# Transformer with gated experts on eight cores: projections of a group before its first transposition, the folded gate's copy sooner, biases added by TensorE products

**Trace summary.** One profiled execution on the slowest core, in us unless ns is written; L12 is line 12 of the kernel. 1 busy time (PEld: TensorE's weight loads), 2 busy tenths in 40 slices (PEclk: granted clock), 3 DMA queues, 4 the chain that ended last, 5 costly groups with the idle time before them and its releaser, 6 DMA issues.

```text
span 158.9 us, 4836 instructions; the slowest of 8 cores (157.6 to 159.0 us)
## 1 busy us (share of the span) xinstructions
PE 138.1 (87%) x1938; PEld 98.0 (62%) x1938; DVE 115.3 (73%) x261; ACT 99.6 (63%) x206; POOL 52.7 (33%) x72
## 2 busy tenths in 40 slices
PE   7799994999899889999998869869994998779982
PEld 5566844955556556477765458659994466247752
DVE  0687767466999999978789999775598443354494
ACT  3125395049797887987939858398480458556370
POOL 1557006994024361291256200463611021022000
PEclk9999997559999999999999999999999699999999
DMA  4999997700070721704400000000000000000000
GB/s 111 115 344 287 355 304 267 278 5 6 0 264 4 176 92 28 240 6 88 182 4 2 4 4 0 4 0 4 4 0 0 2 4 0 0 0 0 0 4 17
DMA packets 3917, 12.75 MB, mean 80 GB/s; under 512 B 692, under 2 KB 1208, under 8 KB 3640
## 3 DMA queue, kind: packets, MB, share of 16 engines
q1 hardware_dynamic: 3896, 12.45, 25.9%
HBM read 12.38 MB, written 0.07 MB: 78 GB/s over the span
## 4 chain that ended last, share of the span: by engine, by line
PE 46%; issue 18%; DVE 15%; POOL 8%; ACT 5%; DMA 5%; SPq 1%; POOLq 0%; DVEq 0%; ACTq 0%
PE PS_ALL L1050 14%; PE PS_ALL L1064 7%; DMA wqk<-in_wqk 5%; POOL gsub L371 4%; PE PS_ALL L1076 4%; PE PS_ALL L1043 3%; PE PS_ALL L1145 2%; PE PS_ALL L1101 2%; DVE ss L692 2%; DVE qkn L700 2%; DVE cmp L780 2%; PE PS_ALL L1088 1%; PE PS_ALL L1235 1%; PE PS_ALL L1168 1%; POOL smx L364 1%
## 5 line engine op out<-in xcount | busy, mean ns | idle before, releaser
L1050 PE MATMUL PS_ALL<-wqk,hT 128*128 128x512 f32 x64 | 34.4, 627 | 0.2 <-POOL wqk L384 0.2
L1064 PEld LDWEIGHTS PS_ALL<-early,qkn 128*128 128x128 f32 x128 | 15.6, 147 | 13.2 <-issue 8.5
L700 DVE TENSOR_TENSOR qkn<-PS_ALL,rstd 128x512 f32<-128x512 f32 x32 | 21.3, 683 | 3.2 <-ACT rstd L499 3.1
L1064 PE MATMUL PS_ALL<-early,qkn 128*128 128x128 f32 x128 | 19.5, 285 | 3.9 <-ACT aT L526 2.3
L692 DVE TENSOR_REDUCE ss<-sq 128x8 f32<-128x512 f32 x32 | 20.7, 680 | 0.8 <-ACT sq L487 0.6
L487 ACT ACTIVATE sq<-PS_ALL 128x512 f32<-128x512 f32 x32 | 17.9, 593 | 4.2 <-PE PS_ALL L1050 3.9
L364 POOL TENSOR_TENSOR smx<-smx,rden 128x512 f32<-128x512 f32 x6 | 7.1, 1189 | 35.4 <-DVE rden L738 35.4
L515 ACT ACTIVATE kT<-PS_ALL,early 64x512 f32<-64x512 f32 x24 | 17.8, 771 | 0.3
L371 POOL TENSOR_TENSOR gsub<-euler,gsub 128x8 f32<-128x8 f32 (+1 forms) x4 | 12.6, 3146 | 12.4 <-DVE gsub L750 12.4
L507 ACT ACTIVATE qT<-PS_ALL,early 128x512 f32<-128x512 f32 x16 | 12.4, 774 | 5.2 <-PE PS_ALL L1064 5.1
L1076 PEld LDWEIGHTS PS_ALL<-kT,qT 128*32 128x32 f32 x512 | 8.3, 117 | 7.9 <-issue 7.8
(11 more groups left out here) (219 smaller groups left out, 271.8 us busy)
## 6 DMA issues: line engine op xcount, KB each, us to landing
fc<-in_fc SPq DMA_DIRECT2D x8, 512.0 KB, 5.8
mid_sb<-in_mid SPq DMA_DIRECT2D x1, 1666.0 KB, 17.4
rows_sb<-in_rows SPq DMA_DIRECT2D x1, 1286.0 KB, 21.4
wqk<-in_wqk SPq DMA_DIRECT2D x4, 256.0 KB, 7.7
mid_sb<-in_mid SPq DMA_DIRECT2D x1, 512.0 KB, 8.8
wout_nat<-in_wout_nat SPq DMA_DIRECT2D x1, 512.0 KB, 9.5
wv_nat<-in_wv_nat SPq DMA_DIRECT2D x1, 512.0 KB, 11.1
wv<-in_wv SPq DMA_DIRECT2D x1, 512.0 KB, 12.1
```

Of the source, the lines that this page charges most:

```text
L700: V.tensor_tensor(heads(qkn[:, cs]), heads(qk_bank(c)), over(rstd[:, 8 * c:8 * (c + 1)], 8, HD), ALU.mult).then_inc(qkn_done, 1)
L1050: M(qk_bank(c), hT[:, P * g:P * (g + 1)], wqk[:, CH * c:CH * (c + 1)], start=True, stop=True).then_inc(qk_mm, 1)
L1064: last = TR(heads_bank(g, r)[:, P * j:P * (j + 1)], qkn[:, CH * r + P * j:CH * r + P * (j + 1)], ident)
```

**Old kernel.**

| what | value |
|---|---|
| time, median of 3 | 163.17 us (162.58 to 164.09) |
| profiled execution | 161.75 us |
| span of its slowest core | 159.0 us (all cores: 157.6 to 159.0) |
| PE busy | 138.1 us, 87% of the span |
| DVE busy | 115.3 us, 73% |
| ACT busy | 99.6 us, 63% |
| POOL busy | 52.7 us, 33% |
| PE at 24 to 27.2 us | 0.84 us busy, granted clock 1.00 |
| PE at 48 to 72 us | 22.20 us busy; DVE 22.75, ACT 20.34 |
| PE at 104 to 125.2 us | 17.35 us busy; DVE 16.18, ACT 13.07 |

**Computes.**

```python
# layer 0: attention, then 8 experts with a capacity; 32 sequences of 32 tokens, width 128
h = ln(x) * ln1_g + ln1_b + silu(t) @ W_ada.T + b_ada
q, k, v = heads(h @ Wqkv.T)                      # 16 heads of 64
q, k = ln(q) * qn_g + qn_b, ln(k) * kn_g + kn_b
x = x + (softmax(q @ k.T / 8) @ v) @ Wout.T
gate = softmax(x @ Wgate.T)
w, idx = top_k(gate.T, tokens / 8)               # per expert
g = ln(x[idx]) * mlp_g + mlp_b
y = gelu_tanh(g @ fc1s.T + b1s) @ fc2s.T + b2s
x[idx] += y * w
# layers 1 and 2: four stages of one form; the first is masked
shift, scale, gate_k = silu(t) @ W + b
x = x + gate_k * (gelu((ln(x) * (1 + scale) + shift) @ w1 + b1) @ w2 + b2)
# layer 3: graph attention of 16 heads over the first 20 nodes, with a mask and
# biases from adj, then x + relu(...)
```

**Patch.**

- In each step `queries_keys(g, 0)` comes ahead of `heads_T(g1, 0)`, and `own_first` after `logits` and `folded_values`.
- ScalarE copies `WG` to `wg_blk` right after the first affine of step 1, and `WU` to `w_u` in step 2 instead of at the end of step 1.
- The exponentials of the gate, a power on GpSimd, become an Exp on ScalarE. The last one needs the table of Exp loaded between `hidden(3)` and `hidden(4)`, and that of Gelu again.
- The bias of the experts is no longer added expert by expert: the weights are transposed on TensorE and multiplied with `b2` [8, 128], and VectorE adds that once. It weighs each expert's product directly from PSUM into `x`.
- In the stages, an identity product puts the second bias into PSUM ahead of the stage's products, in place of two GpSimd operations.
- Experts' products, counts, and the products for the stages are reordered at the end.

```diff
-ROWS = [("b2s", E * D)] + [(n, D) for n in ("f2b0", "f2b0b", "f2b1", "f2b2", "f2b3", "gb0", "gb1", "gb2", "gb3",
+ROWS = [(n, D) for n in ("f2b0", "f2b0b", "f2b1", "f2b2", "f2b3", "gb0", "gb1", "gb2", "gb3",
                                             "b_self", "bout0", "bout1")] + [("w_bias", L), ("b_bias", 1)]
...
-        OUT4 = S0
         out_of = lambda e: S0[:, D * e:D * (e + 1)] if e < 4 else (tb(1), bank(0), tb(0), bank(1))[e - 4][:, 0:D]
         COUNT = X[:, 2 * P + G * E:2 * P + G * E + E]
+        WGT_T, BIAS = X[0:E, 0:P], X[:, P:P + D]
         WG, ADA, WU = S0[:, B:B + PAIRS * E], S0[:, P:P + 8 * GB], own_bank(1)[:, 0:P]
-        FIRST_SHARE = tb(0)[0:GB, 0:2 * D]
+        FIRST_SHARE = tb(1)[0:GB, 0:2 * D]
         LATER_SHARE, QW = bank(2)[0:GB, P:P + 2 * D], bank(2)[:, P:2 * P]
-        gate_out = lambda k: S0[:, 0:D] if k < 3 else bank(2)[:, 3 * P:4 * P]
+        GATE = S0[:, 0:D]
         hid_bank = lambda e: bank(e % 4) if e % 4 < NQ else S1
...
-
-            def gate_exp(n):
-
-                a, b = BATCHES[n]
-                flat = gsub[:, a:b, :].rearrange("p g e -> p (g e)")
-                pool.wait_ge(gsub_done, n + 1)
-                PT(flat, euler[:, E * a:E * b], flat, ALU.pow).then_inc(gexp_done, 1)
...
                         PS(scale[:, k, :], ada_raw[:, k, 1, :], col(f"scale{k}"), 1.0, ALU.add, ALU.add).then_inc(scale_done, 1)
-                if i in (3, 6):
-                    gate_exp(i // 3 - 1)
-                if i == G:
-                    gate_exp(2)
-                    gate_exp(3)
                 if i == 3:
...
             PT(aoff[:, :], aoff[:, :], vb[:, :], ALU.add).then_inc(aoff_done, 1)
-            pool.wait_ge(f2b_done, 2)
-            for k in range(4):
-
-                pool.wait_ge(gadd_done, k + 1)
-                PT(gbias[:, :], gates[:, k, :], row(f"f2b{k}"), ALU.mult).then_inc(gbias_done, 1)
-                pool.wait_ge(gbias_done, k + 1)
-                need(pool, f_res, k)
-                if k == 0:
-                    pool.wait_ge(comb_done, WEIGHED)
-                PT(fxg[:, :], x[:, 0, :], gbias[:, :], ALU.add).then_inc(f_xg, 1)
...
+            def gate_exp(n):
+                gs = slice(*BATCHES[n])
+                act.wait_ge(gsub_done, n + 1)
+                AC(gsub[:, gs, :], gsub[:, gs, :], ACT.Exp).then_inc(gexp_done, 1)
+
...
                     CP(ada_raw[:, :, :, :].rearrange("p k j b -> p (k j b)"), ADA).then_inc(ada_done, 1)
-                if i == 1:
-                    act.wait_ge(wg_mm, 1)
-                    for par in range(2):
-                        rs = slice(HD * par, HD * (par + 1))
-                        CP(wg_blk[rs, :, par, :], WG[rs, :].rearrange("p (r e) -> p r e", e=E)).then_inc(wg_done, 1)
                 if i == 2:
...
             def own_second(i):
-                if i == 1:
-                    act.wait_ge(wu_mm, 1)
-                    CP(w_u[:, :], WU).then_inc(wu_done, 1)
                 if i == 4:
...
+            def copy_folded_gate():
+                act.wait_ge(wg_mm, 1)
+                for par in range(2):
+                    rs = slice(HD * par, HD * (par + 1))
+                    CP(wg_blk[rs, :, par, :], WG[rs, :].rearrange("p (r e) -> p r e", e=E)).then_inc(wg_done, 1)
+
+            def copy_folded_values():
+                act.wait_ge(wu_mm, 1)
+                CP(w_u[:, :], WU).then_inc(wu_done, 1)
+
...
                     affine(g1, 0)
+                if i == 1:
+                    copy_folded_gate()
+                if i == 2:
+                    copy_folded_values()
                 if g2 >= 0:
...
                 head_log(g, 1)
+                if i in (3, 6):
+                    gate_exp(i // 3 - 1)
                 own_second(i)
...
             exponent(G - 1)
-            late_copy()
+            gate_exp(2)
             load_table(ACT.Gelu_apprx_tanh)
             copy_aT(G - 1)
-            for e in range(2, E):
+            late_copy()
+            hidden(2)
+            hidden(3)
+            load_table(ACT.Exp)
+            gate_exp(3)
+            load_table(ACT.Gelu_apprx_tanh)
+            for e in range(4, E):
                 hidden(e)
...
-            b2s = lambda a, b: rows_sb[:, ROW["b2s"][0] + D * a:ROW["b2s"][0] + D * b]
-
-            def with_bias(a, b, out):
-
-                dve.wait_ge(fc2_mm, b)
-                V.tensor_tensor(y_sb[:, a:b, :].rearrange("p e d -> p (e d)"), out, b2s(a, b), ALU.add).then_inc(y_done, 1)
-
-            def weigh(n, a, e):
-
-                need(dve, comb_done, n - 1)
-                if n == 1:
-                    V.tensor_scalar(acc[:, :], a, wgt[:, e:e + 1], None, ALU.mult).then_inc(comb_done, 1)
-                else:
-                    to = acc[:, :] if n % 2 else x[:, 0, :]
-                    V.scalar_tensor_tensor(to, a, wgt[:, e:e + 1], to, ALU.mult, ALU.add).then_inc(comb_done, 1)
-
...
             compare(5)
+            compare(6)
             gate_probs(3)
-            compare(6)
             compare(7)
             V.tensor_reduce(cond[:, :], adjf[:, :].rearrange("p (k l) -> p k l", l=L), AX.X, ALU.add).then_inc(cond_done, 1)
-            V.tensor_reduce(vb[:, :], adjw[:, :].rearrange("p (k l) -> p k l", l=L), AX.X, ALU.add).then_inc(vb_done, 1)
-            dve.wait_ge(cond_done, 1)
-            V.tensor_scalar(amask[:, :], cond[:, :], 0.0, None, ALU.is_gt).then_inc(amask_done, 1)
-            dve.wait_ge(d_rows, 16)
-            with_bias(0, 4, OUT4)
             dve.wait_ge(wgt_done, 1)
-            for e in range(4):
-                if e == 0:
-                    dve.wait_ge(y_done, 1)
-                weigh(e + 1, y_sb[:, e, :], e)
-
-            for e in range(4, E - 1):
-                weigh(e + 1, b2s(e, e + 1), e)
-            for e in range(4, E - 1):
-                dve.wait_ge(fc2_mm, e + 1)
-                weigh(e + E - 4, out_of(e), e)
-
-            dve.wait_ge(comb_done, WEIGHED - 2)
-            V.tensor_tensor(x[:, 0, :], x[:, 0, :], acc[:, :], ALU.add).then_inc(comb_done, 1)
-            dve.wait_ge(comb_done, WEIGHED - 1)
-            dve.wait_ge(fc2_mm, E)
-            V.scalar_tensor_tensor(x[:, 0, :], out_of(E - 1), wgt[:, E - 1:E], x[:, 0, :], ALU.mult, ALU.add).then_inc(comb_done, 1)
+            for e in range(E):
+                if e == 2:
+                    dve.wait_ge(wgtT_mm, 1)
+                    V.tensor_copy(wgtT[:, :], WGT_T).then_inc(wgtT_done, 1)
+                if e == 4:
+                    V.tensor_reduce(vb[:, :], adjw[:, :].rearrange("p (k l) -> p k l", l=L), AX.X, ALU.add).then_inc(vb_done, 1)
+                    dve.wait_ge(cond_done, 1)
+                    V.tensor_scalar(amask[:, :], cond[:, :], 0.0, None, ALU.is_gt).then_inc(amask_done, 1)
+                if e == E - 1:
+
+                    dve.wait_ge(b2_mm, 1)
+                    dve.wait_ge(comb_done, E - 1)
+                    V.tensor_tensor(x[:, 0, :], x[:, 0, :], BIAS, ALU.add).then_inc(comb_done, 1)
+                dve.wait_ge(fc2_mm, max(e + 1, 4))
+                need(dve, comb_done, e if e < E - 1 else E)
+                V.scalar_tensor_tensor(x[:, 0, :], out_of(e), wgt[:, e:e + 1], x[:, 0, :], ALU.mult, ALU.add).then_inc(comb_done, 1)
...
                 V.tensor_tensor(seqs(fh[:, :]), seqs(bank(2)[:, 0:P]), per_seq(scale[:, k, :]), ALU.mult).then_inc(f_h, 1)
-                if k == 0:
-                    dve.wait_ge(gate_mm, 1)
-                    V.tensor_tensor(gates[:, 0, :], gate_out(0), row("gb0"), ALU.add).then_inc(gadd_done, 1)
+                dve.wait_ge(gate_mm, k + 1)
+                V.tensor_tensor(gates[:, k, :], GATE, row(f"gb{k}"), ALU.add).then_inc(gadd_done, 1)
                 if k < 3:
                     V.tensor_copy(share[:, k + 1, 0:HIDDEN[k + 1]], LATER_SHARE[:, 0:HIDDEN[k + 1]]).then_inc(share_done, 1)
-                if k > 0:
-                    dve.wait_ge(gate_mm, k + 1)
-                    V.tensor_tensor(gates[:, k, :], gate_out(k), row(f"gb{k}"), ALU.add).then_inc(gadd_done, 1)
                 if k == 3:
...
                 dve.wait_ge(f_resm, k + 1)
-                dve.wait_ge(f_xg, k + 1)
-                V.tensor_tensor(x[:, 0, :], ft[:, :], fxg[:, :], ALU.add).then_inc(f_res, 1)
+                V.tensor_tensor(x[:, 0, :], ft[:, :], x[:, 0, :], ALU.add).then_inc(f_res, 1)
...
             def weights_T(g):
-                if g == G - 1:
-                    pe.wait_ge(share_done, 1)
                 pe.wait_ge(attn_done, g + 1)
...
-                if i > 0:
+                if i > 1:
                     pe.wait_ge(t_copied, 4 * i - 1)
...
                 if i == 1:
-                    pe.wait_ge(wg_done, 2)
+                    pe.wait_ge(t_copied, 3)
+                    pe.wait_ge(k_copied, 1)
                     pe.wait_ge(d_wvnat, 16)
...
-                pe.wait_ge(t_copied, 4 * G - 1)
-                pe.wait_ge(k_copied, G)
+                pe.wait_ge(at_copied, G - 1)
                 pe.wait_ge(d_mid, 16)
```

(81 more changed lines are left out.)

**Effect.** New time over old: 0.971, so faster.

The changed kernel takes 158.08 us (157.88 to 158.62, 4 runs), the kernel before on the same chip 162.88 us. The ratio is 0.971 with a 95% interval of 0.9632 to 0.9787: 4.8 us faster, where 6.7 to 7 had been forecast. The profiled execution took 158.23 us.

The account below looks back on a forecast made before the run. Three places were said to bound the end: step 1 with its half clock, VectorE at the experts' end, and the stages' waits for GpSimd. 3.5 + 0.3 + 2.7 + 1.2 = 7.7 us, less about 0.7: 156.2 us, range 153.5 to 159.8.

Parts of the forecast that it names:

- the sign: The whole kernel: chances 0.93 faster by over 1%, 0.05 within 1%, 0.02 slower.
- step 1: Early copies: most of TensorE's 2.44 us wait goes, the other copy no longer blocks ScalarE; 3.5 us saved.
- the order of the loop: In the groups, projections first only fills short TensorE gaps while delaying the transposition by one projection; 0.3 us saved.
- a trade it could not see: Whole kernel: about 0.7 us taken off the summed 7.7 us for a trade not visible in the profile rows.
- strongest way to the other side: Seven steps: TensorE's later transposition holds ScalarE and VectorE, eats 7 us; table loads cancel the end's gain; about 164 us.
- The clock: From 27.2 to 36 us, at granted clock 0.50: should hold; TensorE's 8.73 us would be some 4.4 at full clock.
- The experts' end: VectorE bounds there; 4.3 us off it, two ScalarE table loads give back about 1.6; net 2.7 us saved.
- The stages: Three stages: residual's waits up to 0.72 us for GpSimd go, added identity product costs about 0.2 each; net 1.2 us.

**Why the prediction was right on the sign and on step 1, and wrong on the order of the loop.**

**The gain has two causes of about the same size, and a third part of the change takes some 2 us of it back.** 156.2 us had been forecast, with a range of 153.5 to 159.8; 158.08 were measured, 4.8 us less than before (ratio 0.971, interval 0.9632 to 0.9787). The first cause is the moved copies, of the folded gate earlier and of the folded values later: alone they brought the kernel from 162.34 to 158.89 us (0.981, 0.9733 to 0.9886), 3.1 us, and the full change without them gained only 1.2 us (0.9928, 0.988 to 0.9977). No run moved one of the two copies alone. The second cause is what the change does behind the loop: the exponentials on ScalarE, the experts' biases through TensorE, and the stages. With these and the copies, and both orders of the loop as before, the kernel took 155.05 us against 162.42 (0.9572, 0.9494 to 0.965), 7.0 us, so that they add 3.9 us to the copies' 3.1. The third part is the new order of the loop. The forecast had 3.5 us for the copies and 2.7 and 1.2 for the end, 7.4 in all, so up to here it was nearly right in size. It missed because it also counted the new order as a gain; the 0.7 us that it took off for a trade it could not see was too little.

**Step 1, from the first to the second row maximum: forecast 3.5 us, and right in itself.** The forecast read that TensorE's wait for the copy and ScalarE's wait behind the folded values go, and with them the half clock. With the copies moved alone the time from the first to the second row maximum fell from 13.52 to 10.09 us (medians of the cores), 3.4 us, although four of the eight cores still lost the clock. In the full change it fell only to 11.76. The step that failed is the next one.

**The order of projection and transposition: forecast 0.3 us saved, in truth some 2 us lost.** The forecast held that a projection ahead of the first transposition only fills short gaps of TensorE. With the old order alone put back into the changed kernel the ratio to the kernel before went from 0.971 to 0.9588 (interval 0.9513 to 0.9663), which is 0.0122 x 162.4 = 2.0 us. The intervals of these two ratios overlap a little; those of a second pair don't. With the output projection `own_first` also back at its old place, the old order of projection and transposition took the ratio from 0.9745 (0.9665 to 0.9826) to 0.9572 (0.9494 to 0.965), 2.8 us. In the traces of the first pair step 1 fell from 11.76 to 10.02 us in the median. `own_first` back alone changed nothing in the time (157.74 us, 0.9745). Two things happen. First, ScalarE stands at the copy of the transposed heads in its own list, with the exponential of the older group behind it, and VectorE then waits for that exponential (0.85 us, between the fifth and the sixth row maximum). The forecast's own "strongest way to the other side" named that mechanism, at 7 us, and gave it no weight in the sum. Secondly, in step 1 the copy of the folded values comes behind that same copy, and the second transposition needs its bank. The changed kernel, core 3, which has the full clock:

```profile
29.31 0.78 ACT L479 ACTIVATE qT<-PS_ALL,early 128x512 f32<-128x512 f32 x1 [1.71 <-PE PS_ALL L1029]
...
30.39 0.63 PE L1029 MATMUL PS_ALL<-early,qkn 128*128 128x128 f32 x4 [1.12 <-ACT w_u L547]
```

With the old order, core 0, also at full clock:

```profile
27.59 0.78 ACT L479 ACTIVATE qT<-PS_ALL,early 128x512 f32<-128x512 f32 x1 [0.84 <-PE PS_ALL L1029]
...
28.66 0.63 PE L1029 MATMUL PS_ALL<-early,qkn 128*128 128x128 f32 x4 [0.26 <-DVE qkn L691]
```

TensorE's gap is 1.12 us against 0.26, and step 1 takes 10.4 us against 9.55 at the same clock.

**The clock: forecast to hold, it held on three cores of eight.** In the profiled execution of the changed kernel five cores lost it between 26.9 and 29.3 us and took 11.7 to 13.0 us for step 1; those that held it took 10.4. Idle products put into the gaps of step 1 kept the clock at 1.00 on all eight cores from 27 to 36 us and brought step 1 to 11.06 us on every one and the slowest span from 155.4 to 153.7 us. So the clock, and no other property of these cores, is what split step 1. The spans also differ by when a core starts: the first row maximum came between 26.4 and 28.7 us. As the time is that of the slowest core, a clock that holds on some of the cores gives the kernel little: in another execution of the changed kernel seven cores had a mean clock of 1.00, the eighth 0.978 and the longest span, 156.0 us, and the time was 158.62 us, the longest of the four. Filling the gaps gave 156.71 us against 162.34 (0.968, 0.9609 to 0.9752), too near to the 0.971 of the changed kernel to show a gain.

**The experts' end: forecast 2.7 us, found 0.9.** VectorE did lose its waits for GpSimd's powers, and the weights came 1.85 us earlier after the last maximum; the stretch behind them became 0.97 us longer. The failed step is that only VectorE's list was summed and taken as the bound. In the changed kernel, core 0, TensorE works through the experts without a pause that matters:

```profile
106.90:121.40 14.50, 14.15 (x203) 13.50 (x203) 10.19 (x28) 12.10 (x34) 0.57 (x2) 1.00 0.01 2
```

and before, on core 1, from the first second-layer product to the last:

```profile
108.04:121.97 13.93, 13.59 (x204) 13.19 (x202) 10.46 (x27) 9.27 (x30) 5.38 (x5) 1.00 0.01 2
```

TensorE's stretch did not shrink; it grew by 0.57 us. What shrank is VectorE's rest behind its end, from 3.2 us (125.20 minus 121.97) to 1.6 (123.04 minus 121.40). VectorE's other savings went into waits for TensorE, 2.20 us of them for the counts. This is read from the two traces; no run tested it by itself. The Trainium skill, "ScalarE: Activation LUTs", section "What ACT_TABLE_LOAD costs", gives 2.66 us for a switch, a load of 1.28 and a drain of 1.38. Here the trace of the changed kernel, core 0, has the load at 1.28 us, twice, and the next activation 0.01 us behind it:

```profile
108.37 2.11 ACT L509 ACTIVATE hid<-PS_ALL,early 128x128 f32<-128x128 f32 x8
110.50 1.28 ACT L601 ACT_TABLE_LOAD   x1
111.79 0.21 ACT L503 ACTIVATE gsub<-gsub 128x8 f32<-128x8 f32 x1
112.02 1.28 ACT L603 ACT_TABLE_LOAD   x1
113.31 0.89 ACT L509 ACTIVATE hid<-PS_ALL,early 128x128 f32<-128x128 f32 x3
```

The two switches cost 2.6 us together, and neither ahead of a load nor behind it is a drain of 1.38 us seen; in this case the measurement decides.

**The stages: forecast 1.2 us, found 1.4 and another 1.15 on five cores.** At full clock the first stage, which has an added product, became longer, from 5.07 to 5.30 us; the second and third went from 5.49 and 5.48 to 5.02 and 4.79, and the stretch from the fourth to the end from 16.09 to 15.62. The sum is 1.39 us. Not foreseen was that before, on five cores, the first stage took 6.22 us. Core 3 of the kernel before:

```profile
122.52 0.68 PE L1367 MATMUL PS_ALL<-tokens_of,share 4*128 4x128 f32 x4 [2.08 <-DVE xnm L880]
123.13 3.00 PE L1043 MATMUL PS_ALL<-fc,early 128*128 128x512 f32 x4
```

```profile
124.00:126.00 2.00, 2.00 (x4) 0.58 (x3) 0.53 (x2) 1.71 (x3) 0.00 (x0) 0.50 0.00 0
```

TensorE had waited 2.08 us for VectorE's weighted sum, the clock then fell to 0.50, and four products meant to keep it up took 3.00 us and held the first transposition of the stage. In the changed kernel that wait is gone (on core 0 the same product starts at 121.50 us, 0.1 us behind the last expert's), and the first stage takes 5.30 us on all eight cores. With the copies alone moved, and so with the old end of the experts, it again took 6.2 to 6.4 us on five cores of eight. So the forecast's 3.9 us for the experts' end and the stages together came near what was found (3.4 us in the medians of the cores, 3.9 us in the times) by two errors that mostly cancel. The experts gave 1.8 us less than forecast. The stages gave 1.3 us more, most of it a clock that the forecast had not looked at. That part is luck.

**What to carry to other kernels.**

Where engines run ordered lists, ask of every moved instruction which copy it feeds and what stands behind that copy in the other engine's list; filling a gap of the busiest engine can open one in the next. Where one engine's list is shortened, sum the lists of the others over the same stretch, since the longest of them is the gain's limit. A part of a change that loses time hides behind parts that gain: here putting back one order showed 2 us that the total of 4.8 us gained had covered. In these traces waits of 2.1 and 2.4 us on TensorE were followed by half the clock, which cost a core 1.15 us in the first stage and 1.3 to 2.6 us in step 1, and on eight cores it takes only one core that loses it.

**What the runs showed of the hardware.**

- Waits of 2.1 to 2.4 us were followed by a fall from 2.4 to 1.2 GHz (granted clock 1.00 to 0.50), on some cores and not on others: before, the same wait ahead of the first stage (2.06 us on core 1, 2.08 us on core 3) left core 1 at 1.00 and took core 3 to 0.50.
- In step 1 of the changed kernel the clock still fell on five of eight cores behind much shorter gaps (on core 0 at 28.7 us, behind gaps of 0.49 us at 25.0 and 0.39 us at 28.4), while three cores with the same instructions held it. The Trainium skill, "TensorE: Matmul & The Clock Gate", section "What's actually happening", says that the monitor's window runs free and does not start with the kernel, so the point of a transition varies. By that rule the same gap may or may not be punished, and the trace agrees: step 1 took 10.4 us on three cores and 11.7 to 13.0 on five. No run here moved the point at which the gaps fall on a core.
- The power on GpSimd took 4.18 us for 24 elements per partition (before, core 1), and the same exponential on ScalarE 0.22 us (after, core 0).
